# Shifted GpSimd buffers, one sliding comparison for the expert ranks, reordered programs and 14 spare products in the tail

## What was changed

Each buffer built by `skewed` starts two elements (8 bytes) later than it did, and the three tiles of x of a batch are two elements further apart each, as are the rows of ekv from one another by a further three. So the two inputs of GpSimd's elementwise steps start 8 or 12 bytes apart modulo 16 instead of mostly 0. The ranking of the experts subtracted all 8 x 8 pairs of inverse scores and compared the differences with a table `ties`; now the list of 8 is followed by itself times 1 - 2^-24, and one comparison of each with the seven that follow it (a window that slides by one) gives the flags. The table and its two GpSimd steps are gone, and so is the compare instruction; one small multiplication is added. No step changes engine, and the programs of all four engines are put in another order. In the tail 14 spare 128x128 products (`fill`) stand in place of 6, some between `unit_down(7)`, `(8)` and `(9)`, and `unit_down(9)` now stands ahead of `mask_sums(1)` and the choice sums. The reordering of the ScalarE program is left out below.

```diff
+SKEW = 2
...
+        def skewed(name, by, *shape):
+
+            size = math.prod(shape)
+            names = ("a", "b", "c", "d")[:len(shape)]
+            flat = sb(name, [P, by + size])[:, by:by + size]
+            return flat.rearrange(f"p ({' '.join(names)}) -> p {' '.join(names)}", **dict(zip(names, shape)))
...
-        x, apart = sb("x", [P, B, 3, T]), sb("apart", [P, T])
+        x, apart = sb("x", [P, B, 3 * T + 2 * SKEW]), sb("apart", [P, T])
-        mixed = sb("mixed", [P, PARITY, KVR, T])
-        ek_pad, ekv_pad = [sb(n, [P, PARITY, JT, 1 + T]) for n in ("ek", "ekv")]
+        mixed = skewed("mixed", SKEW, PARITY, KVR, T)
+        ek_pad, ekv_pad = sb("ek", [P, PARITY, JT, 1 + T]), sb("ekv", [P, PARITY, JT, SKEW + 2 + T])[:, :, :, SKEW:SKEW + 1 + T]
-        er, inv = [sb(n, [P, PARITY, JT, T]) for n in ("er", "inv")]
+        er, inv = skewed("er", SKEW, PARITY, JT, T), sb("inv", [P, PARITY, JT, T])
-        xek, xekv, xenk, xsb = [sb(n, [P, PARITY, JT, T]) for n in ("xek", "xekv", "xenk", "xsb")]
+        xek, xekv, xsb = [skewed(n, SKEW, PARITY, JT, T) for n in ("xek", "xekv", "xsb")]
+        xenk = sb("xenk", [P, PARITY, JT, T])
-        gated, hidden = sb("gated", [P, 2, OWN]), sb("hidden", [P, 2, OWN])
+        gated, hidden = skewed("gated", SKEW, 2, OWN), sb("hidden", [P, 2, OWN])
...
-        tm = sb("tm", [P, T])
+        tm = skewed("tm", SKEW, T)
-        ties, minus_mix, other_mix = sb("ties", [P, E, E]), sb("minus_mix", [P, KVR]), sb("other_mix", [P, KVR])
+        minus_mix, other_mix = sb("minus_mix", [P, KVR]), sb("other_mix", [P, KVR])
...
-        inverse_score, rank = sb("inverse_score", [P, TILES, E]), sb("rank", [P, TILES, E])
-        beaten, weight_sum = sb("beaten", [P, TILES, E, E]), sb("weight_sum", [P, TILES])
+        inverse_score, rank = sb("inverse_score", [P, TILES, 2 * E]), sb("rank", [P, TILES, E])
+        beaten, weight_sum = sb("beaten", [P, TILES, E, E - 1]), sb("weight_sum", [P, TILES])
...
-            return x[:, b, i, :]
+            return x[:, b, i * (T + SKEW):i * (T + SKEW) + T]
...
             part(1)
+            check(0, 0)
             mix(1, 0)
-            check(0, 0)
+            part(2)
+            mix(1, 2)
             estimate(0, 0)
-            mix(1, 2)
-            part(2)
+            mix(1, 1)
             newton(0, 0)
-            mix(1, 1)
             part(3)
+            check(1, 0)
             mix(2, 0)
             mix(2, 2)
             mix(2, 1)
             scale_and_shift(0)
-            mix(3, 0)
-            check(1, 0)
             estimate(1, 0)
             newton(1, 0)
+            mix(3, 0)
+            mix(3, 2)
+            estimate(1, 1)
             check(1, 1)
-            estimate(1, 1)
...
             project(1, 0, 0)
             project(1, 2, 0)
+            project(1, 1, 0)
+            project(1, 0, 1)
             out_project(0, 0)
             out_project(0, 1)
-            project(1, 1, 0)
-            project(1, 0, 1)
             project(1, 2, 1)
-            gate_means()
             project(1, 1, 1)
             project(2, 0, 0)
+            project(2, 2, 0)
             turn(0, 0)
...
             unit(2)
             turn(2, 0)
             turn(2, 1)
-            turn_sums(0)
+            unit(3)
             unit_down(0)
-            unit(3)
             unit_down(1)
             out_project(3, 0)
             out_project(3, 1)
+            turn_sums(0)
             unit(4)
+            unit(5)
             unit_down(2)
-            unit(5)
             route(1)
-            unit_down(3)
             turn(3, 0)
+            turn(3, 1)
             turn_sums(1)
             unit(6)
-            turn(3, 1)
+            unit_down(3)
             route(2)
             unit_down(4)
             turn_sums(2)
             unit(7)
+            unit(8)
             unit_down(5)
-            unit(8)
             unit(9)
             unit_down(6)
+            fill(3, 0)
+            fill(3, 1)
+            fill(3, 2)
             route(3)
             turn_sums(3)
             unit_down(7)
-            fill(4, 59)
-            fill(4, 52)
+            fill(4, 3)
+            fill(4, 4)
+            fill(4, 5)
+            unit_down(8)
+            mask_sums(0)
+            fill(4, 6)
+            fill(4, 7)
+            fill(4, 8)
+            unit_down(9)
+            fill(4, 9)
+            fill(4, 10)
+            fill(4, 11)
+            mask_sums(1)
+            choice_sums(0)
+            choice_sums(1)
             shared_rows()
-            fill(4, 55)
-            unit_down(8)
-            fill(4, 53)
-            mask_sums(0)
-            choice_sums(0)
-            mask_sums(1)
-            unit_down(9)
-            choice_sums(1)
-            fill(4, 47)
-            fill(4, 56)
+            fill(4, 12)
+            fill(4, 13)
             expert_rows()
 
...
             def scores(i):
+
+
                 tiles, _ = tiles_of(i)
                 dve.wait_ge(gexp_done, i + 1)
-                V.tensor_scalar(inverse_score[:, tiles, :], score[:, tiles, :], 1.0, 3e38, ALU.add, ALU.min)\
+                V.tensor_scalar(inverse_score[:, tiles, 0:E], score[:, tiles, :], 1.0, 3e38, ALU.add, ALU.min)\
                     .then_inc(choice, 1)
+                chose(i, 1)
+                V.tensor_scalar(inverse_score[:, tiles, E:2 * E], inverse_score[:, tiles, 0:E], BELOW, None, ALU.mult)\
+                    .then_inc(choice, 1)
 
             def compare(i):
 
-                tiles, n = tiles_of(i)
-                chose(i, 1)
-                mine = inverse_score[:, tiles, :].rearrange("p n (e o) -> p n e o", o=1).broadcast_to([P, n, E, E])
-                others = inverse_score[:, tiles, :].rearrange("p n (o f) -> p n o f", o=1).broadcast_to([P, n, E, E])
-                V.tensor_tensor(beaten[:, tiles, :, :], mine, others, ALU.subtract).then_inc(choice, 1)
-                V.reciprocal(score[:, tiles, :], inverse_score[:, tiles, :]).then_inc(choice, 1)
-
-            def count_better(i):
 
                 tiles, n = tiles_of(i)
                 chose(i, 2)
-                V.tensor_tensor(beaten[:, tiles, :, :].rearrange("p n e f -> p n (e f)"),
-                                beaten[:, tiles, :, :].rearrange("p n e f -> p n (e f)"),
-                                ties[:, :, :].rearrange("p e f -> p (e f)").rearrange("p (o q) -> p o q", o=1)
-                                .broadcast_to([P, n, E * E]), ALU.is_gt).then_inc(choice, 1)
-                chose(i, 4)
+                mine = inverse_score[:, tiles, 0:E].rearrange("p n (e o) -> p n e o", o=1).broadcast_to([P, n, E, E - 1])
+                first = inverse_score[:, tiles, 1:1 + E]
+                others = bass.AP(tensor=first.tensor, offset=first.offset,
+                                 ap=[list(first.ap[0]), list(first.ap[1]), [1, E], [1, E - 1]])
+                V.tensor_tensor(beaten[:, tiles, :, :], mine, others, ALU.is_gt).then_inc(choice, 1)
+                V.reciprocal(score[:, tiles, :], inverse_score[:, tiles, 0:E]).then_inc(choice, 1)
+
+            def count_better(i):
+
+                tiles, _ = tiles_of(i)
+                chose(i, 3)
                 V.tensor_reduce(rank[:, tiles, :], beaten[:, tiles, :, :], AX.X, ALU.add).then_inc(choice, 1)
 
...
             denominator(0, 1)
+            quotient(0, 1)
             weighted(0, 1)
-            quotient(0, 1)
             value_scan(0, 1)
             numerator(0, 1)
             check(0, 1)
+            weight_scan(1, 0)
+            denominator(1, 0)
+            quotient(1, 0)
             estimate(0, 1)
             newton(0, 1)
-            weight_scan(1, 0)
             weighted(1, 0)
-            denominator(1, 0)
-            quotient(1, 0)
+            value_scan(1, 0)
+            numerator(1, 0)
             weight_scan(1, 1)
             denominator(1, 1)
+            weighted(1, 1)
             quotient(1, 1)
-            value_scan(1, 0)
-            numerator(1, 0)
-            weighted(1, 1)
             value_scan(1, 1)
-            growing_scan(0, 0)
             numerator(1, 1)
-            growing_scan(0, 1)
             weight_scan(2, 0)
             denominator(2, 0)
-            newton(1, 1)
-            cross_in(0, 0)
-            cross_timed(0, 0)
             quotient(2, 0)
...
             count_chosen(0)
             weigh(0)
             logits(1)
+            gate_hidden(9)
+            add_weights(0)
+            scores(1)
             own_choice()
-            scores(1)
             compare(1)
             count_better(1)
-            gate_hidden(9)
             choose(1)
-            add_weights(0)
             count_chosen(1)
             weigh(1)
             add_weights(1)
...
```

More of the change, by code:

```diff
@@ L4 @@
+import math
 from contextlib import ExitStack
@@ L163, in build @@
             "mask_step", "combined", "f_norm", "f_rstd_done", "final")]
-        N_POOL_CONSTS = 8
+        N_POOL_CONSTS = 6
+        BELOW = 1.0 - 2.0 ** -24
```

(115 more changed lines are left out.)

93 lines of the change are left out of this document (35 added, 58 removed).

## The computation

```python
x = _layernorm(x + _L0_attn_ref(x, Wk, Wv, Wr, Wo, spatial_decay, spatial_first, mix_k, mix_v, mix_r))
x = _layernorm(x + _L0_xattn_ref(x, ctx_1024, w, u))
x = _layernorm(x + _L0_ffn_ref(x, gate_w, lb_bias, expert_gate_w, ...))

# attention without a softmax: k, v, r are projections of x mixed with x shifted by one token
def step(carry, kv):                       # one scan over the 512 tokens
    a, b = carry
    kt, vt = kv
    out = (a + exp(u + kt) * vt) / (b + exp(u + kt))
    return ((a * ew + exp(kt) * vt, b * ew + exp(kt)), out)
# then sigmoid(r) * out, projected by Wo

# cross step: a decaying scan A and a growing scan Bm over the tokens
out = A + exp(u + kk) * (vv * Bm + maximum(t - 1.0, 0.0))

# feed-forward: two shared units, and 8 experts of which each token takes the best 2
scores = sigmoid(xf @ gate_w.T + lb_bias)
topw, topi = top_k(scores, 2)
topw = topw / (topw.sum(-1, keepdims=True) + 1e-08)
for e in range(8):
    m = topi == e
    wmean = (topw * m).sum() / maximum(m.sum(), 1)      # over all 2048 tokens
    out = out + where(m.any(-1)[:, None], _mlp(xf, e) * wmean, 0)
```

## The kernel as it stood

| what | value |
| --- | --- |
| three timed runs | 136.21, 137.42, 137.57 us, median 137.42 |
| profiled execution, span of the slowest core (core 4) | 131.8 us |
| spans of the 8 cores | 129.4 to 131.8 us |
| busy: TensorE, VectorE, ScalarE, GpSimd | 88%, 84%, 66%, 64% |
| VectorE busy, 30 to 60 and 60 to 90 us | 28.57 and 29.20 of 30 us |
| VectorE busy, 105 to 120 and 120 to 132 us | 14.33 of 15 and 6.31 of 12 us |
| TensorE busy, 15 to 30 us, clock share | 15.00 of 15 us, 0.81 |
| TensorE busy, 105 to 120 us, clock share | 9.62 of 15 us, 0.94 |
| TensorE busy, 120 to 132 us, clock share | 7.48 of 12 us, 0.78 |

### Profiler output for the unedited kernel

One profiled execution on the slowest core, in us unless ns is written; L12 is line 12 of the kernel. 1 busy time (PEld: TensorE's weight loads), 2 busy tenths in 40 slices (PEclk: granted clock), 3 DMA queues, 4 the chain that ended last, 5 costly groups with the idle time before them and its releaser, 6 DMA issues.

```text
span 131.8 us, 1863 instructions; the slowest of 8 cores (129.4 to 131.8 us)
## 1 busy us (share of the span) xinstructions
PE 116.0 (88%) x526; PEld 76.1 (58%) x526; DVE 110.9 (84%) x197; ACT 87.5 (66%) x226; POOL 84.9 (64%) x91
## 2 busy tenths in 40 slices
PE   7899999999999999799589998999999866939960
PEld 7854444854452754334147787787687644728850
DVE  1548969807999999999999999999999999994962
ACT  3103935886999599899799989959998423421400
POOL 7203795498759399998789299565787884310621
PEclk9999888888899998899999999999999999995599
DMA  3899999999500401300000320000000000000002
GB/s 85 240 238 290 320 295 362 339 344 320 207 0 0 159 2 20 139 0 0 0 0 0 73 91 2 0 0 0 5 2 0 0 0 5 0 0 0 0 0 80
DMA packets 5145, 11.93 MB, mean 90 GB/s; under 512 B 1168, under 2 KB 2448, under 8 KB 4752
## 3 DMA queue, kind: packets, MB, share of 16 engines
q1 hardware_dynamic: 4848, 11.68, 28.3%
q10 hardware_dynamic: 288, 0.14, 0.4%
HBM read 11.55 MB, written 0.26 MB: 90 GB/s over the span
## 4 chain that ended last, share of the span: by engine, by line
PE 35%; DVE 17%; ACT 15%; issue 12%; POOL 12%; DMA 4%; POOLq 1%; SPq 0%; ACTq 0%; DVEq 0%
PE bank L849 11%; PE bank L847 10%; PE bank L877 8%; DMA x<-x_turned 4%; PE bank L979 3%; POOL rstd L367 3%; ACT x L570 3%; ACT x L582 2%; ACT x L591 2%; POOL xek L403 2%; POOL mixed L344 2%; DVE xek L1239 2%; ACT bank L626 1%; DVE total L1411 1%; PE bank L964 1%
## 5 line engine op out<-in xcount | busy, mean ns | idle before, releaser
L849 PE MATMUL bank<-mixed,wk 128*128 128x512 f32 x48 | 26.8, 642 | 0.4 <-POOL mixed L344 0.4
L847 PE MATMUL bank<-x,wk 128*128 128x512 f32 x48 | 26.7, 640 | 0.0
L964 PE MATMUL bank<-x_turned,gu 128*128 128x256 f32 x80 | 19.0, 383 | 0.9 <-DVE gated L1254 0.8
L849 PEld LDWEIGHTS bank<-mixed,wk 128*128 128x128 f32 x48 | 9.7, 203 | 13.5 <-issue 11.5
L964 PEld LDWEIGHTS bank<-x_turned,gu 128*128 128x128 f32 x80 | 14.9, 191 | 3.7 <-DVE gated L1254 1.2
L877 PE MATMUL bank<-wo,ekv 128*128 128x256 f32 x64 | 15.7, 400 | 0.6 <-ACT bank L626 0.5
L877 PEld LDWEIGHTS bank<-wo,ekv 128*128 128x128 f32 x64 | 12.4, 198 | 5.2 <-ACT bank L626 2.7
L344 POOL TENSOR_TENSOR mixed<-mixed,x 128x512 f32<-128x512 f32 x9 | 11.4, 1274 | 5.2 <-ACT mixed L542 5.2
L847 PEld LDWEIGHTS bank<-x,wk 128*128 128x128 f32 x48 | 9.3, 204 | 8.8 <-issue 8.6
L979 PE MATMUL bank<-dn,hidden 128*128 128x256 f32 x40 | 11.9, 422 | 1.4 <-ACT inv L688 1.2
L1130 DVE TENSOR_TENSOR_SCAN bank<-bank,ek 128x512 f32<-128x512 f32 x8 | 9.8, 1225 | 3.2 <-ACT ek L522 3.1
(11 more groups left out here) (160 smaller groups left out, 267.8 us busy)
## 6 DMA issues: line engine op xcount, KB each, us to landing
x<-x_turned SPq DMA_DIRECT2D x11, 256.0 KB, 7.3
gu<-gate_up SPq DMA_DIRECT2D x1, 2560.0 KB, 17.8
ctx<-ctx_turned SPq DMA_DIRECT2D x4, 512.0 KB, 6.1
rows<-x_rows SPq DMA_DIRECT2D x3, 512.0 KB, 7.3
dn<-down SPq DMA_DIRECT2D x1, 1280.0 KB, 20.6
wk<-w_kvr SPq DMA_DIRECT2D x5, 128.0 KB, 5.6
wo<-w_o SPq DMA_DIRECT2D x1, 256.0 KB, 8.0
out<-total SPq DMA_DIRECT2D x2, 128.0 KB, 1.7
```

The lines of the kernel that those rows point to most:

```text
L847: pe.matmul(bank[:, :], wk[:, m, j, 1, :], x_in(b, 2), start=True, stop=False)
L849: pe.matmul(bank[:, :], wk[:, m, j, 0, :], mixed[:, b % PARITY, m, :], start=False, stop=True)\
L964: last = pe.matmul(kvr_banks[u % 2][:, g * OWN:(g + 1) * OWN], gu[:, k, u, g, :], x2_turned[:, k, :], start=g == 0 and k == 0, stop=k == J ...
```

## Expected

VectorE was taken to bound 30 to 120 us, TensorE's projections the start and a serial chain the tail. Savings of 0.3 + 1.0 + 1.1 + 1.0 = 3.4 us gave 134.0 us, likely 131.5 to 136.5 us.

## Timing with the edit

New time over old: 0.9847, so faster.

The changed kernel took 134.69 us (median of 4 runs, 134.44 to 134.93) against 136.82 us of the kernel before (4 runs, 136.21 to 137.57): a ratio of 0.9847, with a 95% interval of 0.9804 to 0.9891. That is 2.1 us or 1.5% less. All ratios here are worked out over the executions in which neither die of the chip ran behind the other at a lower clock, so they can differ by a few tenths of a percent from the quotient of the two medians.

The account below looks back on a forecast made before the run.

Parts of the forecast that it names:

- four terms: GpSimd's faster products 0.3 us, earlier projections in the front 1.0, shorter ranking 1.1, last down product 1.0: 3.4 us.
- The step that failed: Whole kernel: VectorE almost never idle from 30 to 120 us; TensorE's projections bind the start, a serial chain the tail.
- The new order in the front: Front: batch 1's projections ahead of the first output projection cut VectorE's 5.2 us wait for v projections; 1.0 us counted.
- Shifted buffers for GpSimd: Body: some 30 GpSimd products go from 1.27 to 1.10 us, about 5 us less busy; 0.3 us on VectorE's path.
- The shorter ranking: Tail: compares of 0.82 and 0.29 us go for two steps of about 0.1 us and smaller windows; 1.1 us net.
- The last down product out of the chain: Tail: the 1.92 us product moves ahead of the masks' and weights' sums, spare products holding the clock; about 1.0 us.
- 0.3 us at the expert rows: Last norm: a faster end of the expert rows may give 0.3 us of 0.71 us on GpSimd's side; none counted.
- The way to slower: GpSimd inputs 8 bytes apart cost 0.24 us more on 30 steps, feeding VectorE late: 139.5 us; slower by over 1% 0.06.

## Looking back

### Why the prediction was right in direction and range, and too large in size

The forecast was 134.0 us, 3.4 us under the 137.42 us then known, from four terms; measured were 134.69 us, 2.1 us under 136.82.

**The main cause of the 2.1 us is the tail, where TensorE's clock no longer falls.** With the new ranking and the new tail put alone into the kernel before, it took 135.26 against 136.73 us, a ratio of 0.9862, beside 0.9847 of the whole change. At a clock of 0.81 the old tail took 16.32 us from the last router sums to the last norm in the slowest core, where the clock fell (0.56 from 120 to 128 us), and 14.17 us in a core of the same execution where it stayed at 0.81. The new ranking and tail in the kernel before took 14.16 us, in every core; the changed kernel took 13.75 us. So some 2.1 us of the slowest core's tail went with the fall of the clock, and 0.4 us with shorter work. As the metric is the slowest core, the spread that went counts in full. Which part of the change holds the clock is not settled, as more than one seems to. The new order and the spare products without the ranking gave a ratio of 0.9889, at a clock of 0.95. The ranking alone made cores at a mean clock of about 0.85 faster by 1.6 us. Without any spare product the clock fell to 0.57 in one core, and four of the eight cores lost 1.4 to 2.2 us.

**The step that failed: TensorE binds only at the start and in the tail, as "from 30 to 120 us VectorE is almost never idle".** That was read from a traced execution in which TensorE had a clock of 0.92 from 30 to 60 us and 1.00 from 60 to 105. In the timed runs the mean clock was 0.81 to 0.83. There VectorE was still 28.02 of 30 us busy with the old order between 30 and 60 us, but TensorE was busy for all 30.00 us, so work given to VectorE earlier could not shorten the stretch. Leaving out 12 of TensorE's products (half of the contraction of batches 1 and 2) took the changed kernel from 134.69 to 130.36 us with VectorE's work unchanged, and all of that was won between 29 and 60 us. After 60 us the clock counts too: in one execution of the kernel with the new ranking alone, a core at 0.81 was 1.4 us behind a core at full clock at 60 us and 4.7 us behind at 98 us. The Trainium skill, page "TensorE: Matmul & The Clock Gate", Part 1, states that a peak-current limiter takes a whole die to 13/16 of 2.4 GHz once three of its cores run dense matmuls. The 0.81 on all cores from about 15 us agrees with the figure; but one chip had cores 4 and 5 at 0.85 while 6 and 7 of the same die had 0.96, so not always the whole die, and that measurement decides. No run here used fewer than three cores.

**The new order in the front, counted as 1.0 us: it gave nothing at 0.81.** VectorE was fed earlier, and this was paid back. Its busy time from 15 to 30 us rose from 9.41 to 13.69 us, and from 30 to 60 us fell from 28.57 (28.02 at a clock of 0.81) to 22.58. With the ranking, the tail and the old buffer places the same in both, the new order of the body took 135.88 us and the old one 135.26: it cost 0.6 us by itself. At a higher clock it looks otherwise. At about 0.95 the last router sums came at 109.9 us in the changed kernel and at 111.8 us with the old body and the new tail.

**Shifted buffers for GpSimd, counted as 0.3 us.** The size of one product was right, 1.27 to 1.09 us, but there were 47 of 512 elements and not some 30, and GpSimd's busy time fell by 9.8 us and not by 5. In the kernel before the shift alone gave 0.3 us by the medians and 0.6 us by the ratio of 0.9959. Taken out of the changed kernel it cost 0.7%, 0.9 us. So the shift makes good what the new order costs, and that the two terms together come out above zero is partly luck.

**The shorter ranking, counted as 1.1 us.** The two compares did go. But the first round, for batches 0 to 2 (0.82 of the 1.11 us), runs ahead of the last router sums, and VectorE now waits 0.84 us for TensorE there; that saving fell into a wait. For the second round the way from the last router sums to the factors, at a clock held at 0.81 and with the old order, took 7.17 us with the old ranking and 6.87 us with the new, one core each. That is 0.3 us, the length of the compare that went. The added multiplication was put at about 0.1 us. It took 0.50 and 1.08 us in the changed kernel, each time beside a GpSimd product, and 0.18 and 0.21 us without one. What the ranking gave beyond this is put down to the clock, which stayed at 0.81 through the old tail in two cores with the new ranking; no run separates it further.

**The last down product out of the chain, counted as 1.0 us, and 0.3 us at the expert rows, not counted.** The clock was held, as forecast, and it was worth more than both. The way from the factors to the last norm, the expert rows, went from 8.21 to 6.88 us in the slowest core. Moving the product gave little by itself: where the clock stayed at 0.81, the way from the last router sums to the factors took 6.87 us with the product still between the sums of the choices, and 6.87 to 7.28 us with it moved ahead, all with the new ranking.

**The way to slower** (inputs 8 bytes apart take 1.51 us) did not happen. Pairs 8 bytes apart, such as mixed and x, took 1.09 us. The 1.51 us was no single event, as all eight cores showed 1.48 to 1.51 us for this product of ekv and inv. But the 8 bytes did not make it slow: with the same placing and the new order of the body it took 1.09 us. In the changed kernel this pair is 12 bytes apart, and took 1.09 us. What ran beside it in the kernel before was not looked into.

So the forecast was too large because the front's 1.0 us did not come and most of the ranking's saving fell into a wait, and it was near because the clock held in the tail gave more than was counted for it.

### What to carry to other kernels

Before reading which engine bounds a stage, compare the granted clock of the traced execution with that of the timed runs: with TensorE at 0.92 to 1.00 this body looked bound by VectorE, at 0.81 TensorE bound a good part of it, and the same change was worth 1.5% at 0.81 and 2.9% at 0.95. Look at the clock of every core in a serial tail in which TensorE waits and answers: here it fell there in most cores, and the slowest core paid 2.1 us for it. Spare products and a real product moved into the wait made all eight cores alike. A saving just ahead of a point where the engine waits for another is lost in that wait. And two parts of a change that remove the same loss, as the ranking and the new tail do here, can't be credited with it twice.

### What the runs showed of the hardware

- GpSimd's two-input product of 512 float32 elements took 1.27 us with both inputs equal modulo 16 bytes, and 1.09 us with 8 or 12 bytes between them (first minus second input, modulo 16, from the sizes of the buffers). The sign counts: in the kernel before, er and ekv of batch 0 (12 bytes) took 1.10 us, and those of batch 1 (4 bytes) 1.28 us. One pair 8 bytes apart, ekv and inv of batch 2, took 1.51 us there, 1.16 to 1.18 us in the kernel with only the ranking and the tail changed, and 1.09 us with the new order of the body.
- A VectorE multiplication of 32 elements per partition took 0.18 us alone, and 0.50 us (changed kernel) or 0.58 us (new ranking and tail alone) where a GpSimd product of 256 elements ran beside it; it ended within 0.06 us of that product. One of 96 elements took 0.21 and 1.08 us. That the two engines wait for one another here is inferred from these ends; no run was made for it.
- TensorE's granted clock differed between executions, chips and even pairs of cores, for one and the same program: 0.81 to 0.83 in nearly all cores on one chip, 0.92 to 0.98 on another, and 0.85 beside 0.96 in one execution on a third. The kernel before took 136.73 us on the one and 132.55 us on the other.
- Gaps in TensorE's work did not bring the clock back to 1.00 on the chip that ran at 0.81: with 25.67 of 30 us busy it was 0.78. Without spare products in the tail it fell to 0.57 in one core (112 to 120 us) and stayed at 1.00 in another, in one execution of one program, on the chip whose cores differed; four of the eight cores lost 1.4 to 2.2 us there.
